# Routed expert blocks: token rows moved by indirect DMA through DRAM in place of one-hot matmuls, and a bias selector of 128 rows

## The chip, the core and the metric

The kernel runs on one core of a Trainium2 chip, as one launch. The metric is the device time of that launch in microseconds (us). The time before is 3126.76 us, the median of 3 runs (3126.7 to 3131.03).

## The reference, cut to what matters

Six layers run in a row on 512 token rows of width 512. The change touches the last one, a transformer layer with 8 experts, of which each token uses 2:

```python
tok = x.reshape(-1, d)                               # 512 tokens, d = 512
probs = softmax(tok @ gate_w.T + gate_b)
topv, topi = top_k(probs, 2);  topv = topv / topv.sum(-1, keepdims=True)
combine = zeros_like(probs).at[arange(n)[:, None], topi].set(topv)
for e in range(8):                                   # hidden width 2048
    h = relu(tok @ w1[e].T + b1[e]) @ w2[e].T + b2[e]
    moe_out = moe_out + combine[:, e:e + 1] * h
return _ln(x + moe_out, ln2_g, ln2_b)
```

## The kernel before, in words

The five engines run hand-written instruction streams, each in its own order, held together by semaphores. A wait holds everything behind it on the same engine. SP issues all DMAs on one queue.

**Slots and blocks.** The last layer (functions `moe_*`, tensors `F_*`) sorts the 1024 (token, expert) pairs into 15 blocks (`MB`) of 128 slots, so that every block belongs to one expert. A block is worked in 4 steps (`NFB`), one for each 512 columns of the hidden width, so there are 60 steps (`MS`). For step n, PE runs in `moe_tensor`: `up(n)` (one bias matmul at L2179, then 12 matmuls at L2182), `turn(n-1)` (4 transposes of the hidden values, L2193), `down(n-2)` (12 matmuls at L2206, summed over the 4 steps of a block in the bank `Y_BANK`).

**Weights.** Each step needs 1024 KB of w1 and 1024 KB of w2. SP loads them into two buffers each (`F_raw`, `weights` at L1865). Every weight is split into a high part (ACT, `upper`, L1976) and the rest (DVE, `lower`, L2332), and each product is summed from three matmuls. A buffer is loaded anew when `lower` has read it. ACT also does the relu of `up` (L2032) and the high part of the turned hidden values (L2037); DVE does their rest (L2456).

**Rows into blocks and back.** For every block GpSimd (POOL) writes a one-hot matrix `F_slots` of tokens by slots (L1922, L1926) and a selector of the block's bias row (`chosen`, L1910, 64 rows: high parts of b1 in rows 0 to 7, the rest in rows 32 to 39). PE multiplies the tokens by it (`gather`, L2158, for two blocks at a time), transposes it (L2145), and computes the gate weight of every slot (L2150). When a block is done, ACT and DVE scale its rows by the gate weights and split them (L2018, L2448), and PE multiplies them back to the tokens (`scatter`, L2217), on top of the b2 term, in four banks that hold the result until the end. The table `G_USES` lists after which step each of these pieces runs.

**Ahead of the loop** DVE computes the top two experts and each pair's slot (`F_slot_of`, L2404 and L2405). **Behind it** DVE adds the four banks to the tokens (L2461), normalises (from L2305 on), and SP writes the output (L1885).

Of the kernel before, what the change touches and what calls it, by code (L numbers as in the profile page):

```python
# [10 lines left out]
I32 = mybir.dt.int32  # L11
# [57 lines left out]
def build(nc, a, out):  # L69

    top = ExitStack()
    with top:
# [1644 lines left out]
        PAIRS = -(-MB // 2)  # L1717
        U_BANK, T_BANK, Y_BANK, G_BANK = 4, 5, 6, 7
        G_USES = [(-1, x, 0, f) for x in (0, 1) for f in (0, 1)]
        for j_ in range(PAIRS):  # L1720
            G_USES.append((8 * j_, "slots", 2 * j_, 0))
            G_USES.append((8 * j_ + 1, "weights", j_, 0))
            if j_ + 1 < PAIRS:
                G_USES += [(8 * j_ + 2, 0, j_ + 1, 0), (8 * j_ + 3, 0, j_ + 1, 1)]
            if 2 * j_ + 1 < MB:
                G_USES.append((8 * j_ + 4, "slots", 2 * j_ + 1, 0))
            if j_ + 1 < PAIRS:
                G_USES += [(8 * j_ + 5, 1, j_ + 1, 0), (8 * j_ + 6, 1, j_ + 1, 1)]
        G_BY_ACT = [kind in (0, "slots") for _, kind, _, _ in G_USES]

        def g_index(kind, j, f=0):

            return next(i for i, u in enumerate(G_USES) if u[1:] == (kind, j, f))

        def g_out(n):

            by = G_BY_ACT[n]
            return ("g_act" if by else "g_dve"), sum(x == by for x in G_BY_ACT[:n + 1])

        def g_bank(n):  # L1740

            return (U_BANK, T_BANK, Y_BANK, G_BANK)[n] if n < 4 else G_BANK

        def blocks_of(j):
            return min(2, MB - 2 * j)

        def moe_alloc(st):
# [6 lines left out]
            m.x = [sb(f"tok_{x}", [P, NT, D], F32R) for x in ("hi", "lo")]  # L1754
# [24 lines left out]
            m.lat = sb("slot_in_block", [P, MB, 2 * NT])  # L1779
# [3 lines left out]
            m.esel = sb("expert_select", [P, MB, ME])  # L1783
            m.ws = sb("slot_weights", [P, 16])
            m.wtmp = sb("slot_weights_all", [P, ME])
# [23 lines left out]
            with ExitStack() as part:  # L1809
                m.xg = [[sb(f"block_in{j}_{x}", [P, KC, 2 * P], F32R, stack=part) for x in ("hi", "lo")] for j in range(2)]  # L1810
                m.whi = [sb(f"w{j}_hi", [P, 2, FB * D], F32R, stack=part) for j in range(2)]
                m.wlo = [sb(f"w{j}_lo", [P, 2, FB * D], F32R, stack=part) for j in range(2)]
                with ExitStack() as early:
                    m.b1r = sb("b1_row", [2 * 32, FF], stack=early)
# [796 lines left out]
```

## Time and profile before

| | us |
|---|---|
| median of 3 runs | 3126.76 |
| the profiled execution, its own time | 3127.31 |
| its span, first to last instruction | 3125.5 |
| PE busy in the span | 2838.5 (91%) |
| the 60 steps, first bias matmul to last down matmul | 2628.87 to 3103.55 |

The profile is one execution. Its views name an instruction by engine, source line and tensors. A busy share alone does not tell the bound: what counts is which engine has no idle time in a stretch, and what the others wait for there. Matmuls overlap, so what one costs is the distance between two starts and not its duration.

### The profile page before, as it was taken

The page shows a single profiled execution, that of the slowest core. Times are in us where ns is not written, and L with a number is a line of the kernel's source. Part 1 is how long each engine was busy: PE and PEld are TensorE (multiplying, and loading weights), DVE is VectorE, ACT ScalarE, POOL GpSimd, SP SyncE. Part 2 cuts the span into 40 slices and gives each one's busy share as a digit, 9 for nine tenths or more (in the row PEclk, how much of TensorE's full clock was granted, in tenths as well). Part 3 has the DMA queues.
Part 4 walks back from the last instruction along what each step waited for, and adds up shares of the span by engine and source line. Part 5 has one row for each costly group of instructions (what it writes and reads, how often), then busy time and mean ns, then how long its engine had stood idle before and what let it go on. Part 6 is the DMA issues. An engine that isn't in the chain of part 4 may idle for free.

```text
span 3125.5 us, 47289 instructions
## 1 busy us (share of the span) xinstructions
PE 2838.5 (91%) x19210; PEld 2128.3 (68%) x19210; DVE 1547.5 (50%) x2295; ACT 1421.9 (45%) x1968; POOL 434.8 (14%) x329
## 2 busy tenths in 40 slices
PE   8999999999979697999999999989667867999997
PEld 5787787778757484878787888864222325778775
DVE  4423532442256543334423442346998174777666
ACT  3544654564444303334433443334443243666664
POOL 1000000000000001000000000000886204334310
PEclk9999999999999898999999999999888996999999
DMA  3101100110011303001101110010000203777774
GB/s 143 43 1 43 44 30 14 43 43 1 14 63 41 110 1 139 21 23 44 43 10 34 44 43 1 14 70 22 23 0 0 103 3 121 271 268 268 260 261 153
DMA packets 65306, 224.75 MB, mean 72 GB/s; under 512 B 8872, under 2 KB 9512, under 8 KB 54992
## 3 DMA queue, kind: packets, MB, share of 16 engines
q1 hardware_dynamic: 65120, 221.98, 19.9%
q8 instruction: 152, 2.49, 0.3%
q14 instruction: 34, 0.28, 0.0%
HBM read 219.80 MB, written 2.16 MB: 71 GB/s over the span
## 4 chain that ended last, share of the span: by engine, by line
PE 75%; DVE 13%; issue 5%; ACT 5%; DMA 1%; POOL 1%; DVEq 0%; SPq 0%; ACTq 0%; POOLq 0%
PE banks L496 19%; PE banks L484 15%; PE banks L2182 6%; PE banks L2206 5%; PE banks L504 5%; PE banks L539 5%; DVE banks L1688 3%; PE banks L864 2%; PE banks L554 2%; PE banks L1138 2%; DVE E_weighed L1697 1%; DVE A_ctx_lo L641 1%; PE banks L442 1%; PE banks L2158 1%; PE banks L1181 1%
## 5 line engine op out<-in xcount | busy, mean ns | idle before, releaser
L670 DVE TENSOR_REDUCE A_maxima<-A_probs 128x1 f32<-128x402 f32 (+1 forms) x192 | 128.5, 704 | 417.6 <-ACT A_probs L333 415.9
L2332 DVE TENSOR_TENSOR F_w_lo<-F_raw,F_w_hi 128x2048 fp32r<-128x2048 f32 x120 | 276.2, 2307 | 96.9 <-ACT F_w_hi L1976 96.6
L668 DVE CUSTOM_DVE_ANT_0 D_probs<-banks,D_score_bias 128x402 f32<-128x402 f32 (+1 forms) x192 | 131.4, 712 | 384.5 <-PE banks L504 298.5
L1976 ACT ACTIVATE F_w_hi<-F_raw 128x2048 fp32r<-128x2048 f32 x120 | 228.4, 1917 | 17.3 <-PE banks L2105 17.3
L1600 PE MATMUL banks<-E_weighed,ident 128*128 128x512 f32 x256 | 145.5, 719 | 69.5 <-POOL E_weighed L1450 51.1
L484 PE MATMUL banks<-A_ctx_hi,A_wk_hi 128*128 128x402 f32 x512 | 190.8, 373 | 1.2 <-DVE A_queriesT L700 1.2
L484 PE MATMUL banks<-D_ctx_hi,D_wk_hi 128*128 128x402 f32 x512 | 189.7, 370 | 0.0
L484 PE MATMUL banks<-A_ctx_hi,A_wk_lo 128*128 128x402 f32 x512 | 178.2, 348 | 0.0
L484 PE MATMUL banks<-D_ctx_hi,D_wk_lo 128*128 128x402 f32 x512 | 177.4, 346 | 0.0
L484 PE MATMUL banks<-A_ctx_lo,A_wk_hi 128*128 128x402 f32 x512 | 177.2, 346 | 0.0
L484 PE MATMUL banks<-D_ctx_lo,D_wk_hi 128*128 128x402 f32 x512 | 176.3, 344 | 0.0
L496 PE MATMUL banks<-A_wv_hi,A_ctx_hi 128*128 128x512 f32 (+1 forms) x416 | 166.2, 399 | 0.0
L496 PE MATMUL banks<-D_wv_hi,D_ctx_hi 128*128 128x512 f32 (+1 forms) x416 | 166.2, 399 | 0.0
L315 ACT ACTIVATE D_values<-banks 128x512 f32<-128x512 f32 (+1 forms) x104 | 62.1, 597 | 225.9 <-PE banks L496 225.9
L1600 PEld LDWEIGHTS banks<-E_weighed,ident 128*128 128x128 f32 x256 | 55.0, 226 | 160.1 <-POOL E_weighed L1450 65.1
L496 PE MATMUL banks<-A_wv_hi,A_ctx_lo 128*128 128x512 f32 (+1 forms) x416 | 163.9, 394 | 0.0
L496 PE MATMUL banks<-D_wv_hi,D_ctx_lo 128*128 128x512 f32 (+1 forms) x416 | 163.9, 394 | 0.0
L496 PE MATMUL banks<-A_wv_lo,A_ctx_hi 128*128 128x512 f32 (+1 forms) x416 | 163.7, 394 | 0.0
L496 PE MATMUL banks<-D_wv_lo,D_ctx_hi 128*128 128x512 f32 (+1 forms) x416 | 163.7, 394 | 0.0
L315 ACT ACTIVATE A_values<-banks 128x512 f32<-128x512 f32 (+1 forms) x104 | 62.1, 597 | 222.9 <-PE banks L496 222.9
L1458 POOL TENSOR_TENSOR E_drives<-E_w_in_x,E_B_and_C 128x1024 f32<-128x1024 f32 x64 | 148.3, 2352 | 94.1 <-DVE E_B_and_C L1647 94.1
L308 ACT ACTIVATE D_keysT<-banks,D_biases 128x402 f32<-128x402 f32 x128 | 75.7, 591 | 181.6 <-PE banks L484 181.6
(430 smaller groups left out, 6506.1 us busy)
## 6 DMA issues: line engine op xcount, KB each, us to landing
F_raw<-in_F_w_dram SPq DMA_DIRECT2D x120, 1024.0 KB, 4.9
A_ctx_raw<-in_ctx_dram SPq DMA_DIRECT2D x32, 804.0 KB, 4.4
D_ctx_raw<-in_ctx_dram SPq DMA_DIRECT2D x32, 804.0 KB, 4.4
C_w_raw<-in_C_w_qkv_dram SPq DMA_DIRECT2D x4, 1536.0 KB, 7.4
F_w_in<-in_F_w_in_dram SPq DMA_DIRECT2D x1, 3072.0 KB, 10.0
C_w_o<-in_C_w_o_dram SPq DMA_DIRECT2D x1, 2048.0 KB, 11.0
E_w_in_x<-in_E_w_in_dram SPq DMA_DIRECT2D x1, 2048.0 KB, 8.1
E_w_in_gate<-in_E_w_in_dram SPq DMA_DIRECT2D x1, 2048.0 KB, 13.3
```

Of the source, the lines that this page charges most:

```text
L484: last = pe.matmul(PB[:, z, 0:TQ], m.wk[w][:, k, g * P:(g + 1) * P], x[:, k, c * TQ:(c + 1) * TQ], start=(k == 0 and w == 0 and x is m.hi) ...
L496: last = pe.matmul(PB[0:r, z, :], x[:, k, c * P:c * P + r], m.wv[w][:, k, :], start=(n == 0), stop=(n == 3 * KC - 1))
L504: return pe.matmul(PB[:, S_BANK + 2 * j + c % 2, 0:TQ], m.qblk[r, g, :], m.kT[r, c * TQ:(c + 1) * TQ], start=True, stop=True)
L539: last = pe.transpose(PB[0:r, z, c % 4 * P:(c % 4 + 1) * P], m.p[:, j, c * P:c * P + r], ident[:])
L668: ins = dve.tensor_tensor_reduce(dst, src, side, 1.0, NEG, ALU.add, ALU.max, mx)
L670: ins = dve.tensor_reduce(mx, m.p[:, j, t0:t0 + n], AX.X, ALU.max)
L1458: pool.tensor_tensor(m.dr[:, q % NB], at(m.du, c).unsqueeze(1).to_broadcast([P, SU, N]), m.bc[:, q * SU:(q + 1) * SU, :], ALU.mult).then_i ...
L1600: last = pe.matmul(PB[:, par, :], ident[:], m.wh[:, q % NB, j, :], start=False, stop=(q == NU - 1 and j == SU - 1))
L1976: act.activation(m.whi[j][:, n % 2, :], m.raw[j][:, n % 2, :], ACT.Copy).then_inc(s[f"w{j + 1}_hi"], 1)
L2182: last = pe.matmul(PB[:, U_BANK, :], m.xg[j % 2][x][:, k, o * P:(o + 1) * P], w[0][:, n % 2, k * FB * P:(k + 1) * FB * P], start=False, st ...
L2206: last = pe.matmul(PB[:, Y_BANK, :], m.h[x][:, n % 2, c * P:(c + 1) * P], w[1][:, n % 2, c * D:(c + 1) * D], start=(q == 0 and c == 0 and ...
L2332: dve.tensor_tensor(m.wlo[j][:, n % 2, :], m.raw[j][:, n % 2, :], m.whi[j][:, n % 2, :].bitcast(F32), ALU.subtract).then_inc(s[f"w{j + 1}_ ...
```

## The change

Token rows no longer pass PE on their way into the blocks and back. The slot numbers are cast to integers (`F_row_of`), and GpSimd issues 8 indirect DMAs that write the 512 token rows, each to its two slots, into a DRAM tensor `slot_rows_in` of 1920 rows. That tensor is zeroed before, by one DMA of 1920 rows near the layer's start. SP loads each block's 128 rows as a plain tile; PE transposes it (4 transposes, `block_turned`), ACT and DVE split it from the bank (`block_T`). A finished block is copied by ACT unscaled to a tile (`rows_out`), and SP stores it to `slot_rows_out`. After the last block GpSimd issues 8 indirect DMAs that fetch each token's two rows into `F_hold`, and DVE multiplies them by the gate weights and adds them (`add_back`). The b2 term is added to the tokens at step 2 (`add_rest`). The tensors of the one-hot matrices, the matmuls with them, the split of the tokens (L2003, L2355), the split of the block output and the slot weights are gone. The bias selector and the split bias have 128 rows, the added ones zero. The choice of the experts of blocks 8 to 14 stands behind the slot numbers instead of ahead of them.

```diff
@@ moe_sync
+            sp.wait_ge(s["zeroed"], 1)
+            sp.dma_start(m.x_rows.rearrange("(i p) d -> p i d", p=P), m.t1[:, 0:1, :].to_broadcast([P, MB, D]))\
+              .then_inc(s["x_zero"], 16)
+            def block_in(i):
+                if i >= 2:
+                    sp.wait_ge(s["x_full"], i - 1)
+                sp.dma_start(m.xb[:, i % 2, :], m.x_rows[i * P:(i + 1) * P, :]).then_inc(s[f"block_{i % 2}"], 16)
+            def block_out(i):
+                sp.wait_ge(s["y_out"], i + 1)
+                sp.dma_start(m.y_rows[i * P:(i + 1) * P, :], m.yb[:, i % 2, :]).then_inc(s[f"y_stored_{i % 2}"], 16)
             for n in range(MS):
+                if n == 1:
+                    sp.wait_ge(s["x_in"], 2 * NT * 16)
+                    block_in(0)
+                    block_in(1)
+                if n >= 2 and (n + 6) % 4 == 0 and (n + 6) // 4 < MB:
+                    block_in((n + 6) // 4)
+                if n >= 7 and (n - 7) % 4 == 0:
+                    block_out((n - 7) // 4)
@@ moe_gpsimd
+            pool.memset(m.t1[:, 0, :], 0.0).then_inc(s["zeroed"], 1)
+            pool.wait_ge(s["slots_known"], 1)
+            pool.wait_ge(s["x_zero"], 16)
+            for c in range(2 * NT):
+                pool.indirect_dma_start(m.x_rows, bass.IndirectOffsetOnAxis(m.ai[:, c:c + 1].bitcast(U32), 0), m.t1[:, c % NT, :], None)\
+                    .then_inc(s["x_in"], 16)
-                pool.tensor_scalar(m.bsel[0:64, i % 2, :], m.ef[0:64, i:i + 1].to_broadcast([64, P]), m.part[0:64, 1:2], None,
+                pool.tensor_scalar(m.bsel[:, i % 2, :], m.ef[:, i:i + 1].to_broadcast([P, P]), m.part[:, 1:2], None,
                                    ALU.is_equal).then_inc(s["bias_on"], 1)
+            for i in range(MB):
+                chosen(i)
+            pool.wait_ge(s["y_stored_0"], 16 * ((ROWS_OUT + 1) // 2))
+            pool.wait_ge(s["y_stored_1"], 16 * (ROWS_OUT // 2))
+            for t in range(NT):
+                for k in range(2):
+                    c = k * NT + t
+                    pool.indirect_dma_start(m.hold[:, k, t, :], None, m.y_rows, bass.IndirectOffsetOnAxis(m.ai[:, c:c + 1].bitcast(U32), 0))\
+                        .then_inc(s[f"y_back_{t}"], 16)
@@ moe_scalar
+            def rows_out(i):
+                act.wait_ge(s["down_full"], NFB * (i + 1))
+                if i >= 2:
+                    act.wait_ge(s[f"y_stored_{i % 2}"], 16 * (i // 2))
+                act.activation(m.yb[:, i % 2, :], PB[:, Y_BANK, :], ACT.Copy).then_inc(s["y_out"], 1)
@@ moe_vector
+            def block_T(i):
+                dve.wait_ge(s["x_hi"], i + 1)
+                if i >= 2:
+                    dve.wait_ge(s["up_full"], NFB * (i - 1))
+                hi, lo = (x[:].rearrange("p k n -> p (k n)") for x in m.xg[i % 2])
+                dve.tensor_tensor(lo, PB[:, G_BANK, :], hi.bitcast(F32), ALU.subtract).then_inc(s["x_lo"], 1)
+            def add_back(t):
+                for k in range(2):
+                    if k == 0:
+                        dve.wait_ge(s[f"y_back_{t}"], 32)
+                    if k:
+                        dve.wait_ge(s["y_added"], 2 * t + 1)
+                    dve.scalar_tensor_tensor(m.t1[:, t, :], m.hold[:, k, t, :], m.wt[:, k * NT + t:k * NT + t + 1],
+                                             m.t1[:, t, :], ALU.mult, ALU.add).then_inc(s["y_added"], 1)
```

On PE, behind the last down matmuls of a step, the kernel before has at the busiest places the following (`F_slots,F_tok_hi` is a gather, `F_slots_T` a scatter; the scatter's other 6 matmuls and then the next step's bias follow):

```order
L2206 MATMUL banks<-F_w_hi,F_hidden_T_lo 128x512
L2206 MATMUL banks<-F_w_lo,F_hidden_T_hi 128x512
L2158 MATMUL banks<-F_slots,F_tok_hi 128x256 x8
L2217 MATMUL banks<-F_block_out_hi,F_slots_T 128x512
L2217 MATMUL banks<-F_block_out_lo,F_slots_T 128x512
```

The changed kernel has once in four steps, between the down matmuls and the bias matmul (`F_b_split,F_bias_select`), the transposes of the next block's rows, and in the other steps nothing:

```order
L2166 MATMUL banks<-F_w_hi,F_hidden_T_lo 128x512
L2166 MATMUL banks<-F_w_lo,F_hidden_T_hi 128x512
L2122 MATMUL banks<-ident,F_rows_in 128x128 x4
L2139 MATMUL banks<-F_b_split,F_bias_select 128x512
L2142 MATMUL banks<-F_w_hi,F_block_in_hi 128x512
```

So gather, slot transposes, slot weights and scatter are gone from PE, and 4 transposes a block have come.

On POOL the kernel before has, from the memset of the bias rows on (two blocks shown, the pattern goes on to the last block):

```order
L1902 MEMSET F_b_row 64x2048
L1922 ISA
L1922 TENSOR_SCALAR F_slots<-F_lane,F_slot_in_block 128x128 x4
L1922 TENSOR_SCALAR F_slots_second<-F_lane,F_slot_in_block 128x128 x4
L1926 TENSOR_TENSOR F_slots<-F_slots,F_slots_second 128x4x128
L1922 TENSOR_SCALAR F_slots<-F_lane,F_slot_in_block 128x128 x4
L1922 TENSOR_SCALAR F_slots_second<-F_lane,F_slot_in_block 128x128 x4
L1926 TENSOR_TENSOR F_slots<-F_slots,F_slots_second 128x4x128
L1910 TENSOR_SCALAR F_bias_select<-F_expert_of,F_partition 64x128 x2
```

and in the changed kernel this is all that is left to the end of the program:

```order
L1902 MEMSET F_b_row 128x2048
L1907 DMA slot_rows_in<-F_tok,F_row_of 1920x512 x8
L1915 ISA
L1915 TENSOR_SCALAR F_bias_select<-F_expert_of,F_partition 128x128 x15
L1926 DMA F_hold<-slot_rows_out,F_row_of 128x512 x8
```

The 8 indirect stores stand ahead of the loop, the 8 indirect loads behind it, and inside the loop POOL has the 15 selectors alone.

## Rows read from the trace of the kernel before

**Rows 1.** Busy time by stretch: us, engines (instructions), granted PE clock, DMA share, GB/s

```profile
2629.00:3089.00 460.00, 459.66 (x2200) 365.93 (x2200) 324.82 (x233) 299.74 (x276) 149.56 (x122) 0.99 0.73 263
2860.00:2868.00 8.00, 8.00 (x42) 6.74 (x41) 6.89 (x7) 5.56 (x5) 0.00 (x0) 1.00 0.99 372
2456.00:2462.00 6.00, 6.00 (x15) 2.65 (x16) 0.75 (x1) 0.00 (x0) 1.69 (x2) 1.00 0.89 348
```

**Rows 2.** Chain that ended last, up matmuls of single steps: start, us, what

```profile
2629.34 2.97 PE banks L2182 x12
...
2781.04 2.94 PE banks L2182 x12
...
2788.05 2.95 PE banks L2182 x12
...
2804.92 2.92 PE banks L2182 x12
...
2811.46 2.92 PE banks L2182 x12
...
3089.15 2.92 PE banks L2182 x12
```

**Rows 3.** Timeline of one step without routing work, with the idle time before

```profile
2805.18 0.39 PE L2182 MATMUL banks<-F_w_hi,F_block_in_lo 128*128 128x512 f32 x1
...
2807.45 0.39 PE L2182 MATMUL banks<-F_w_lo,F_block_in_hi 128*128 128x512 f32 x1
...
2808.85 3.73 ACT L1976 ACTIVATE F_w_hi<-F_raw 128x2048 fp32r<-128x2048 f32 x2
...
2810.64 0.39 PE L2206 MATMUL banks<-F_w_lo,F_hidden_T_hi 128*128 128x512 f32 x1
2810.80 2.29 DVE L2332 TENSOR_TENSOR F_w_lo<-F_raw,F_w_hi 128x2048 fp32r<-128x2048 f32 x1 [1.11 <-ACT F_w_hi L1976]
2810.96 0.18 PEld L2179 LDWEIGHTS banks<-F_b_split,F_bias_select 64*128 64x128 f32 x1 [0.35 <-issue]
...
2811.39 0.19 PEld L2182 LDWEIGHTS banks<-F_w_hi,F_block_in_hi 128*128 128x128 f32 x1 [0.25 <-issue]
...
2811.72 0.39 PE L2182 MATMUL banks<-F_w_hi,F_block_in_lo 128*128 128x512 f32 x1
```

**Rows 4.** One tensor's view, the weight buffers over the loop: time to landing

```profile
DMA to landing us min/median/max: 4.5/4.9/8.3
```

**Rows 5.** Timeline from the gate to the first step

```profile
2591.29 0.23 ACT L2005 ACTIVATE F_gate_probs<-F_gate_probs 128x32 f32<-128x32 f32 x1 [2.14 <-DVE F_gate_probs L2352]
...
2593.71 0.18 DVE L2358 TENSOR_REDUCE F_gate_scalars<-F_gate_probs 128x4 f32<-128x32 f32 x1
...
2607.21 0.17 DVE L2405 TENSOR_REDUCE F_slot_of<-F_positions 128x4 f32<-128x32 f32 x1
...
2607.89 4.59 POOL L1922 TENSOR_SCALAR F_slots<-F_lane,F_slot_in_block 128x128 fp32r<-128x128 f32 x4 [33.52 <-DVE F_slot_in_block L2406]
...
2608.57 2.29 DVE L2415 TENSOR_TENSOR F_b_split<-F_b_row,F_b_split 32x2048 fp32r<-32x2048 f32 x1
2612.46 2.32 POOL L1922 TENSOR_SCALAR F_slots_second<-F_lane,F_slot_in_block 128x128 f32<-128x128 f32 x4
...
2628.87 0.47 PE L2179 MATMUL banks<-F_b_split,F_bias_select 64*128 64x512 f32 x1 [0.94 <-issue]
```

**Rows 6.** Groups by line on POOL: busy us, mean ns of one, idle before

```profile
L1899 POOL TENSOR_TENSOR x_rows<-x_rows,F_rows 128x512 f32<-128x512 f32 x4 | 4.9, 1273 | 0.0
```

**Rows 7.** DMA issues of the last stretch: count, KB each, us to landing

```profile
out_dram<-x_rows SPq DMA_DIRECT2D x8, 128.0 KB, 2.4
```

**Rows 8.** Timeline behind the last step

```profile
3103.15 0.39 PE L2206 MATMUL banks<-F_w_lo,F_hidden_T_hi 128*128 128x512 f32 x1
...
3107.27 2.48 DVE L2461 TENSOR_TENSOR F_tok<-banks,F_tok 128x512 f32<-128x512 f32 x4 [2.23 <-PE banks L2217]
3109.79 2.47 DVE L2305 BATCH_NORM_STATS2 F_stats<-F_tok 128x6 f32<-128x512 f32 x4
```

More of the change, by code:

```diff
@@ L1713, in build, with turned_in @@
             pass
-        PAIRS = -(-MB // 2)
         U_BANK, T_BANK, Y_BANK, G_BANK = 4, 5, 6, 7
[L1719 to L1745, printed above, removed]
+        ROWS_OUT = MB
+        def turned_in(n):
+            return [i for i in range(1, MB) if 4 * (i - 1) + 1 == n]
         def moe_alloc(st):
@@ L2001, in moe_scalar @@
                 act.activation(m.HT[:, k, :], PB[:, k, :], ACT.Copy).then_inc(s["tok_cols"], 1)
-            for t in range(NT):
-                act.activation(m.x[0][:, t, :], m.t1[:, t, :], ACT.Copy).then_inc(s["tok_hi"], 1)
             act.wait_ge(s["gate_chain"], 3)
@@ L2162, in moe_tensor, with block_turned @@
-            for u in range(4):
-                gather(u)
+                pe.matmul(PB[:, t, :], m.combT[:, t, :], m.b2[:], start=True, stop=True).then_inc(s["b2_full"], 1)
+            def block_turned(i):
+                pe.wait_ge(s[f"block_{i % 2}"], 16 * (i // 2 + 1))
+                if i:
+                    pe.wait_ge(s["x_lo"], i)
+                for k in range(KC):
+                    last = pe.transpose(PB[:, G_BANK, k * P:(k + 1) * P], m.xb[:, i % 2, k * P:(k + 1) * P], ident[:])
+                last.then_inc(s["x_full"], 1)
@@ L2209, in down @@
                 last.then_inc(s["down_full"], 1)
-            def scatter(i):
-                pe.wait_ge(s["y_lo"], i + 1)
-                pe.wait_ge(s["g_act"], g_out(g_index("slots", i))[1])
-                for t in range(NT):
-                    for x in range(2):
-                        last = pe.matmul(PB[:, t, :], m.back[:, i % 2, t * P:(t + 1) * P], m.y[x][:],
-                                         start=False, stop=(i == MB - 1 and x == 1))
-                last.then_inc(s["scattered"], 1)
-            for n in range(MS + 3):
+            for n in range(MS + 2):
                 if n < MS:
@@ L2225, in moe_tensor @@
                     turn(n - 1)
-                if 2 <= n <= MS + 1:
+                if n >= 2:
                     down(n - 2)
-                for u, (step, *_) in enumerate(G_USES):
-                    if step == n:
-                        gather(u)
-                if n >= 6 and (n - 6) % NFB == 0:
-                    scatter((n - 6) // NFB)
+                for i in turned_in(n):
+                    block_turned(i)
         GATE_STEPS = 14
@@ L2450, in moe_vector @@
+            block_T(0)
+            dve.wait_ge(s["x_in"], 2 * NT * 16)
+            for n in range(MS + 3):
+                for i in turned_in(n - 1):
+                    block_T(i)
+                if n == 2:
+                    dve.wait_ge(s["b2_full"], NT)
+                    for t in range(NT):
+                        add_rest(t)
+                    dve.wait_ge(s["moe_added"], NT)
                 if n + 1 < MS:
```

182 lines of the change are left out of this document (46 added, 136 removed).

## The prediction

> **What bounds the kernel now.** First comes the busy time by stretch [rows 1]: over the 460 us of the expert loop PE is busy for 459.66, DVE for 324.82, ACT for 299.74, and the DMA engines for 0.73 of the time at 263 GB/s. No other engine comes near, so the loop is worth what PE's stream is worth. PE's chain [rows 2] gives the steps: from the first step's up (2629.34) to the last one's (3089.15) are 459.81 us for 59 steps, 7.79 us each. A step without routing work takes 6.54 (2804.92 to 2811.46), so 1.25 us a step, 74 us in all, are gather, slot transposes, slot weights and scatter, PE's slow moments among them. The timeline inside such a step [rows 3] shows a second loss. Ten starts in a row, 2805.18 to 2807.45, stand 0.227 us apart. Across the 64-row bias matmul this breaks: its weight load sits idle 0.35 us and the next one 0.25, and from the last down (2810.64) to the second matmul of the next up (2811.72) go 1.08 us for three starts. Ahead of the loop and behind it the order of single steps counts [rows 5, 8]; there nothing overlaps, and every new DMA is paid in full.
>
> **The loop.** The bias matmul with 128 rows has the same form as the up matmuls. I take it to run at their pace: three starts are 0.68 us in place of 1.08, 0.40 saved a step, and a bare step falls to 6.14. If the break came from something else, the gain is nothing. The routing work leaves PE, and 4 transposes a block come in. Their nearest row is a step with 4 slot transposes behind it: 2781.04 to 2788.05 is 7.01 [rows 2], 0.47 above the bare step. So 59 x 6.14 + 14 x 0.47 = 362.3 + 6.6 = 368.9. The first up then follows small transposes alone and not a gather that had PE busy; at half the clock its 2.97 us [rows 2] can grow by as much again, so add 3.0. At step 2 DVE adds the b2 banks to the tokens, 4 adds as in 2.48 us [rows 8], ahead of the low half of a weight that PE needs; about 0.5 us of that is covered, so add 2.0. Loop: 373.9, against 459.8, gives **-85.9**.
>
> What hides the rest: ACT and DVE have at most 299.74 / 59 = 5.1 and 324.82 / 59 = 5.5 us of work a step [rows 1], and lose more than they gain (a block now needs two ACT copies and one DVE subtraction of a bank, and before two more of each). The order holds too: a w2 low half starts at 2810.80 and ends at 2813.09 [rows 3], and in the shorter step the down that reads it would start at 2810.64 + 0.23 + 2.96 + 0.35 = 2814.2, with 1.1 us to spare. With that cover gone, what is late is added to every step. On SP, the new block loads and stores stand in front of weight loads. The store of block i waits for ACT's copy, which stands ahead of the weight split whose low half the next load on SP waits for anyway; the block load waits for transposes some 7 steps back. Both cost SP issue time alone. POOL's selectors wait for an up two blocks back and are needed a block later. The memset and the zeroing DMA at the layer's start are ready 100 us before use, and no first load stands behind them but the first weights, which are needed late: nothing.
>
> **Ahead of the loop.** Without the split of the tokens the step at 2593.71 can follow the exponential (2591.29 + 0.23) at once, about 2.1 us earlier [rows 5]. Four small steps move behind the slot numbers and one comes in, 0.2 us each: 0.6 earlier. The slots, known at 2607.4, are then known at 2604.7. Then come 8 indirect stores on POOL. No indirect DMA is in the trace. The nearest rows: POOL's selector writing takes 2.32 / 4 = 0.58 us alone [rows 5], its op over the same 128x512 tile 1.27 [rows 6], and the four that were held up 4.59 / 4 = 1.15 [rows 5]. I take 1.27, the row with the same tile, as POOL's time for one, with 0.5 and 3 as bounds, since a list of addresses may cost less or more than a pass over the tile. 8 x 1.27 = 10.2, then landing as a 128 KB store does, 2.4 [rows 7]; a plain load of the block 2.4; the transposes, slowly, 0.9; ACT's copy 0.6 and DVE's 0.7; hops 0.2. The first bias matmul starts at 2604.7 + 17.4 = 2622.1 in place of 2628.87: **-6.8**. Here the new wait is SP's for all 8 stores; behind it stand the loads of w1 for step 3 and w2 for step 1, which have two steps of time.
>
> **Behind the loop.** Before, 2.69 us of adds follow the scatter, and the statistics start 6.24 us after the last down (3103.55 to 3109.79) [rows 8]. Now: ACT's copy 0.6, the block's store 2.4 [rows 7], 8 indirect loads 10.2, landing 2.4, two multiply-adds of 0.75, hops 0.4: 17.5. **+11.3**. What follows is the same.
>
> **Sum.** -85.9 - 6.8 + 11.3 = -81.4. The profiled execution took 3127.31 (its span 3125.5), which is 0.6 above the median of 3126.76. 3127.3 - 81.4 = 3045.9, so **3046 us**.
>
> **A rule against it.** Two POOL groups of the same work take 4.59 and 2.32 us, and the longer one runs while DVE subtracts two tiles in SBUF for 2.29 us (2608.57) [rows 5]: POOL stood still for just that long. The same subtraction now falls into the 8 indirect stores, and DVE's multiply-adds, which read two SBUF tiles, fall into the last 6 of the 8 indirect loads. The Trainium skill ("SBUF — State Buffer", section "Who interferes with whom") says that DVE and GpSimd share a port pair under an exclusive lock, and that descriptors for a GpSimd DMA starve while it is held. The trace agrees for POOL's arithmetic; whether making addresses is held in the same way, no row shows.
>
> **The rivals.**
> 1. *POOL is held by DVE while it makes addresses.* +2.3 ahead of the loop, and up to 6 x 0.75 = 4.5 behind it: 3052.7. For it speak the 4.59 us [rows 5]; against it, that a tail that waits for data leaves DVE idle most of the time.
> 2. *DMA becomes the bound of the loop.* A block moves 8 x 1.05 + 2 x 0.26 = 8.91 MB. PE's 4 x 6.14 + 0.47 = 25.0 us need 356 GB/s. Eight us in the loop show 372 at a share of 0.99, and six us before it 348 [rows 1]. At 348 a block takes 25.6 us: + 0.6 x 15 = 9, 3055. At 327, as a guess for reads and writes mixed, 27.2: +33, 3079. Against it: loads landed in 4.9 us (8.3 at most) [rows 4], and with a step of 6.14 a load may take about 8 before its buffer is late.
> 3. *The bias matmul keeps its gap* (the change doesn't do there what it says): 59 x 0.40 = 23.6 back, 3069.5. Against it: no other matmul in the step has such an idle weight load.
> 4. *Slower: POOL's price for one indirect DMA.* It enters 16 times, 8 ahead of the loop and 8 behind it, and nothing covers either. At 3 us the time is 3046 + 16 x 1.73 = 3074. The gain is used up at 1.27 + 81.4 / 16 = 6.4 us each; at 8, 62 ns for each of 128 rows, it is 3154. For it: 128 addresses and their lists may be made one by one. Against it: POOL's rows on 128 partitions all lie at 0.6 to 1.3.
>
> **How the numbers follow.** Forecast (3030 to 3062, the first rival in it with 0.12): 0.64. DMA bound: 0.14, 3050 to 3085. The gap kept: 0.06, 3065 to 3080. POOL at 2.5 to 6.2 us an indirect DMA: 0.11, 3066 to 3125. POOL above 6.4: 0.05. Low end: indirect DMAs at 0.5 us take 16 x 0.77 = 12.3 off, 3034, and less clock loss 3 more, so 3030. High end: 3085 holds the DMA bound, the kept gap and POOL up to 3.7 us, and leaves out some 0.13; below 3030 I leave 0.03. A measurement of this kernel tells 0.2%, some 6 us, from no change. Faster than that: 0.94; within it, POOL between 6.0 and 6.7 us: 0.01; slower: 0.05.
>
> **What would show it.** Right: steps of about 6.15 us with PE busy all through and no idle ahead of the bias weight load, granted clock near 1.00, 8 POOL DMAs ahead of the first up and 8 behind the last down at 1 to 1.5 us each, the first up about 2622, about 17 us from the last down to the statistics. Wrong: PE waiting for low halves of weights while those wait for loads (rival 2), an idle bias load (rival 3), POOL DMAs of several us (rival 4), gaps in POOL's DMAs of the length of DVE's subtractions (rival 1).

## The result and the profile of the changed kernel

| | before, us | changed, us |
|---|---|---|
| median of 4 runs each, on one chip | 3128.49 (3126.7 to 3131.03) | 3049.44 (3047.97 to 3050.52) |
| ratio of the times, 95% interval | | 0.9746 [0.9730, 0.9763] |
| the profiled execution, its own time | 3127.31 | 3049.91 |

The changed kernel is faster by 79 us, where 81 were forecast (3046 us; 3030 to 3085). The two profiled executions differ by 77.4. Where these came from, with the marks at which the pieces are cut:

| piece | before | changed | difference | predicted |
|---|---|---|---|---|
| all that lies ahead of the layer's output projection (its first matmul starts at) | 2558.48 | 2562.44 | +4.0 | 0 |
| output projection to the first bias matmul | 70.39 | 66.04 | -4.35 | -6.8 |
| first bias matmul to the last step's up | 460.28 | 371.71 | -88.6 | -85.9 |
| last step's up to the statistics | 20.64 | 32.17 | +11.5 | +11.3 |

The first line of the table is no effect that the change can be shown to have: among the executions profiled for the experiments below, whose code up to there is that of the changed kernel, this matmul starts anywhere between 2556.15 and 2565.33. What set it in each was not followed up. Inside the layer the sum is -81.4, as predicted, but that it agrees to the last digit is luck: the gain in the loop was put 2.7 us too low, the gain ahead of it 2.5 too high, and the two misses cancel.

Busy time by stretch (us, then busy us and instructions of PE, weight loads, DVE, ACT, POOL, then granted PE clock, DMA share, GB/s), to be read against [rows 1]:

```profile
2629.00:3000.00 371.00, 366.59 (x1740) 301.97 (x1739) 308.49 (x193) 289.29 (x262) 20.21 (x13) 0.99 0.96 344
2700.00:2800.00 100.00, 100.00 (x481) 82.81 (x480) 84.19 (x53) 79.38 (x73) 6.40 (x4) 1.00 0.99 356
```

PE is still busy all the time in the middle of the loop, at the granted clock of 1.00 (2.4 GHz). But the DMA engines, at a share of 0.73 over the loop before, now stand at 0.96 over the loop and at 0.99 in its middle. Two resources reach their end at once; the experiments have to say which of them sets the pace.

The chain that ended last (start, us, what), in four stretches: the row numbers to the first up, the start-up of the loop, steps in the middle, the end:

```profile
2608.41 0.18 DVE F_row_of L2345
...
2608.68 0.82 issue
2609.50 1.18 POOL slot_rows_in L1907
...
2610.99 2.71 POOL slot_rows_in L1907
...
2614.01 0.97 POOL slot_rows_in L1907
...
2620.37 2.74 DMA slot_rows_in<-F_tok,F_row_of
...
2623.13 2.62 DMA F_rows_in<-slot_rows_in
...
2625.80 1.13 PE banks L2122 x4
...
2629.24 4.72 PE banks L2142 x12
...
2643.75 2.49 DVE F_tok L2381 x4
...
2646.26 2.30 DVE F_w_lo L2281
...
2705.39 2.72 PE banks L2142 x12
...
2711.53 2.72 PE banks L2142 x12
...
2718.12 2.75 PE banks L2142 x12
...
2768.21 2.75 PE banks L2142 x12
...
2823.50 9.29 DMA F_raw<-in_F_w_dram
...
3000.19 2.72 PE banks L2142 x12
...
3015.04 2.01 DMA slot_rows_out<-F_rows_out
...
3017.82 1.06 POOL F_hold L1926
...
3027.19 3.69 DMA F_hold<-slot_rows_out,F_row_of
...
3032.36 2.46 DVE F_stats L2253 x4
```

- *Ahead of the loop.* POOL issues 8 indirect stores. Six behind the second stand 1.27 us apart (0.97 of making addresses and 0.30 of issue), which is the price that the prediction took. The second takes 2.71. The last store lands 2.74 us after its start, the block's load takes 2.62, the transposes 1.13 at half the clock.
- *Start-up.* The first up takes 4.72 us in place of 2.72. DVE's adds at step 2 (2.49) stand ahead of a low half of a weight (2646.26) that PE waits for.
- *The middle.* A bare step is 2711.53 - 2705.39 = 6.14 us, as predicted; two blocks take 2768.21 - 2718.12 = 50.09, one 25.05, which is 4 x 6.14 and 0.49 for the 4 transposes (0.47 predicted). In one place PE does wait for a load: it lands 9.29 us after its start (2823.50), and two steps take 6.87 and 6.63 us where the same steps of the other blocks take 6.14 and 6.50, 0.86 more in all.
- *The end.* The last down ends at 3014.39, the statistics start at 3032.36: 17.97 us, against 6.24 before [rows 8] and 17.5 predicted.

The timeline (start, us, engine, line, operation, matrix rows and columns, shapes, idle time before) shows the bias matmul inside a bare step and, further down, POOL and DVE behind the last step:

```profile
2710.92 0.39 PE L2166 MATMUL banks<-F_w_lo,F_hidden_T_hi 128*128 128x512 f32 x1
...
2711.14 0.39 PE L2139 MATMUL banks<-F_b_split,F_bias_select 128*128 128x512 f32 x1
2711.15 0.19 PEld L2142 LDWEIGHTS banks<-F_w_hi,F_block_in_hi 128*128 128x128 f32 x1
...
2711.60 0.39 PE L2142 MATMUL banks<-F_w_hi,F_block_in_lo 128*128 128x512 f32 x1
...
3022.81 1.54 DVE L2376 SCALAR_TENSOR_TENSOR F_tok<-F_hold,F_weight_of,F_tok 128x512 f32<-128x512 f32 x2 [11.51 <-DMA F_hold<-slot_rows_out,F_row_of]
3022.93 1.45 POOL L1926 DMA_INDIRECT F_hold<-slot_rows_out,F_row_of  x1 [0.30 <-issue]
...
3025.93 0.95 POOL L1926 DMA_INDIRECT F_hold<-slot_rows_out,F_row_of  x1 [0.30 <-issue]
```

From the last down to the second matmul of the next up go 2711.60 - 2710.92 = 0.68 us, where [rows 3] had 1.08; no weight load sits idle. Behind the loop one of the 8 indirect loads, the fifth, takes 1.45 in place of 0.95: it begins 0.12 us after DVE's first multiply-add, which takes 0.75 and reads two SBUF tiles, and ends 0.82 behind it. The seventh (3025.93) also ends 0.82 behind a multiply-add, but it began when only 0.14 us of that was left, and takes its 0.95.

### The profile page after: what moved, and what is told of

It is laid out like the page before. It is cut to its first block, busy times and chain, and to the rows that moved or that the text cites. A ratio compares the mean times of both kernels' runs of the same rounds, so it can differ in the third digit from the quotient of the medians.

```text
span 3048.1 us, 46095 instructions
## 1 busy us (share of the span) xinstructions
PE 2738.9 (90%) x18714; PEld 2059.6 (68%) x18714; DVE 1532.5 (50%) x2254; ACT 1408.3 (46%) x1948; POOL 303.4 (10%) x211
## 4 chain that ended last, share of the span: by engine, by line
PE 72%; DVE 14%; issue 5%; ACT 5%; DMA 2%; POOL 1%; DVEq 0%; SPq 0%; ACTq 0%; POOLq 0%
PE banks L496 19%; PE banks L484 15%; PE banks L2142 5%; PE banks L504 5%; PE banks L2166 5%; PE banks L539 5%; DVE banks L1688 4%; PE banks L864 2%; PE banks L554 2%; PE banks L1138 2%; DVE E_weighed L1697 1%; DVE A_ctx_lo L641 1%; PE banks L442 1%; PE banks L1181 1%; PE banks L2037 1%
```

## The experiments

Every run stands beside runs of the kernel before on the same chip (medians 3129.98, 3131.51, 3131.38 and 3131.06 in the four groups). Since the time ahead of the layer moves by several us from one execution to the next, a difference of 2 to 4 us is read inside the layer, from marks of the profile, and the median stands beside it. The theory at the start: PE's stream sets the loop, the bias matmul's 64 rows cost 0.40 us a step, POOL's addresses are paid in full at both ends, and DVE holds POOL there.

### The bias selector alone, in the kernel before

```diff
...
-                m.b1s = sb("b1_split", [2 * 32, FF], F32R, stack=part)
+                m.b1s = sb("b1_split", [P, FF], F32R, stack=part)
...
-                pool.tensor_scalar(m.bsel[0:64, i % 2, :], m.ef[0:64, i:i + 1].to_broadcast([64, P]), m.part[0:64, 1:2], None,
+                pool.tensor_scalar(m.bsel[:, i % 2, :], m.ef[:, i:i + 1].to_broadcast([P, P]), m.part[:, 1:2], None,
...
-                pe.matmul(PB[:, U_BANK, :], m.bsel[0:64, i % 2, :], m.b1s[:, q * FB * P:(q + 1) * FB * P], start=True, stop=False)
+                pe.matmul(PB[:, U_BANK, :], m.bsel[:, i % 2, :], m.b1s[:, q * FB * P:(q + 1) * FB * P], start=True, stop=False)
...
```

> The kernel before with one part of the change alone: selector and split bias of 128 rows, the one-hot routing kept. Theory: the break around the bias matmul comes from its 64 rows between matmuls of 128. Then a bare step falls from 6.54 to 6.14 us and the whole by 59 x 0.40 = 23.6, 3128.5 to about 3105; the idle 0.35 us ahead of the bias weight load and the 0.25 behind it vanish. Rival: the break comes with the start of a new accumulation or with the wait for the low half of the weight; then the step stays at 6.54 and the time at 3128.

Measured: 3105.72 us (3101.12 to 3107.61), ratio 0.9917 [0.9897, 0.9937], 24.3 us less. Two bias matmuls around a bare step in the timeline of this run:

```profile
2800.38 0.39 PE L2179 MATMUL banks<-F_b_split,F_bias_select 128*128 128x512 f32 x1
2806.52 0.39 PE L2179 MATMUL banks<-F_b_split,F_bias_select 128*128 128x512 f32 x1
```

6.14 us, with the routing work still in the loop around it. From the first bias matmul to the last one this profile shows 436.31 us against 459.78 before, 23.5 less. The break came from the 64 rows. The Trainium skill ("TensorEngine Tiling (Array Packing)", section "Tiling Modes") says that a change of tiling mode drains the array; these runs agree, with 0.40 us for one 64-row matmul among 128-row ones. They do not show what happens inside PE.

### The bias selector back to 64 rows, in the changed kernel

```diff
-                pool.tensor_scalar(m.bsel[:, i % 2, :], m.ef[:, i:i + 1].to_broadcast([P, P]), m.part[:, 1:2], None,
+                pool.tensor_scalar(m.bsel[0:64, i % 2, :], m.ef[0:64, i:i + 1].to_broadcast([64, P]), m.part[0:64, 1:2], None,
...
-                pe.matmul(PB[:, U_BANK, :], m.bsel[:, i % 2, :], m.b1s[:, q * FB * P:(q + 1) * FB * P], start=True, stop=False)
+                pe.matmul(PB[:, U_BANK, :], m.bsel[0:64, i % 2, :], m.b1s[0:64, q * FB * P:(q + 1) * FB * P], start=True, stop=False)
```

> The changed kernel with this one part undone: selector and split bias of 64 rows in the bias matmul, the rest as changed. Theory (PE sets the loop): 59 x 0.40 = 23.6 us come back, 3049.4 to about 3073, bare steps of 6.54, and the DMA rate in the loop falls from 356 to about 335 GB/s. Rival (the loop of the changed kernel stands as much on DMA as on PE): part of the gap is hidden behind transfers that PE had waited for anyway, and less than 15 us come back, below 3064.

Measured: 3075.86 us (3069.0 to 3079.64), ratio 0.9825 [0.9801, 0.9848], 26.4 us more than the changed kernel. From the first bias matmul to the last one the profile shows 394.79 us against 371.32: 23.5 more, as expected. A block in the middle takes 26.66 us for 25.05, 0.40 a step. The same stretch as above, by busy time:

```profile
2700.00:2800.00 100.00, 100.00 (x450) 76.90 (x449) 80.42 (x49) 74.02 (x67) 4.77 (x4) 1.00 0.94 334
```

PE sets the pace at both step lengths, and the DMA rate follows it (334 and 356 GB/s). The change is thus two changes that add up: about 24 us from the selector, and the rest of the 79, some 54 (3129.98 - 3075.86), from the routing work that left PE, with both ends of the loop already paid for.

### Two of three products: what comes next behind PE

The edit stands in `up` and `down` alike.

```diff
-                    for x, w in ((0, m.whi), (1, m.whi), (0, m.wlo)):
+                    for x, w in ((0, m.whi), (0, m.wlo)):
```

> The changed kernel with the product of the low activations and the high weights left out of every step: 8 matmuls of 24 less, 8 x 0.227 = 1.8 us of PE a step, every load kept. It asks what is next behind PE. Theory (DMA is nearly as much the bound): a block still moves 8.91 MB, which at 372 GB/s takes 24.0 us in place of 25.0, so the loop falls by 15 x 1.0 = 15 us at most, to 3034, PE idle between steps and waiting for low halves that wait for loads. Rival (DMA has room to spare): the step falls to DVE's 5.2 us, the loop by 59 x 0.93 = 55, to 2995.

Measured: 3026.27 us (3025.08 to 3028.2), ratio 0.967 [0.9652, 0.9687], 23 us less than the changed kernel. The profiled executions differ by 24.8, of which 6.3 lie ahead of the output projection (2556.15 here). From the first bias matmul to the last block's store go 368.23 us against 386.56, 18.3 less, of which the last two downs, with 4 matmuls less each, can be 1.8. That leaves 16.5 for the loop, near the 15 that the theory gave as the most; its 3034 was missed by 8 us, since the 6.3 and the 1.8 come on top. The step does not fall to DVE's 5.2. By busy time, and a piece of the chain:

```profile
2700.00:2800.00 100.00, 84.41 (x378) 62.31 (x377) 88.99 (x56) 84.14 (x78) 3.00 (x4) 1.00 1.01 376
```

```profile
2686.61 7.82 DMA F_raw<-in_F_w_dram
...
2694.45 1.92 ACT F_w_hi L1971
...
2696.40 2.31 DVE F_w_lo L2281
...
2698.72 7.41 DMA F_raw<-in_F_w_dram
```

PE has gaps now, the DMA share is 1.01 at 376 GB/s, and the chain goes round load, high half, low half, next load into the same buffer, with no PE in it. Loads land in 7.3 us in the middle of this loop, in 5.8 in the changed kernel. At 376 GB/s a block of 8.91 MB takes 23.7 us, and the changed kernel's 25.05 is only 1.35 above it. Rival 2 of the prediction was that near, and as long as a block moves as many bytes at this rate, all further work saved on PE is worth about 15 x 1.35 = 20 us.

### DVE's split of the bias behind the 8 stores

```diff
-            dve.wait_ge(s["b1_split"], 1)
-            dve.tensor_tensor(m.b1s[32:64, :], m.b1r[32:64, :], m.b1s[32:64, :].bitcast(F32), ALU.subtract)\
-               .then_inc(s["b1_split"], 2)
...
-            block_T(0)
             dve.wait_ge(s["x_in"], 2 * NT * 16)
+            dve.wait_ge(s["b1_split"], 1)
+            dve.tensor_tensor(m.b1s[32:64, :], m.b1r[32:64, :], m.b1s[32:64, :].bitcast(F32), ALU.subtract)\
+               .then_inc(s["b1_split"], 2)
+            block_T(0)
```

> The changed kernel with DVE's subtraction for the split bias (2.28 us, two SBUF tiles) moved behind the wait for the 8 indirect stores. Theory (POOL is held by that subtraction): all 8 stores on POOL then stand 1.27 us apart, none takes the 2.71 of the second one now; the first bias matmul comes 1.7 us sooner after the first store, and the time falls by 1.7 to about 3047.7. Rival (the second store is slow for another reason, such as a first use or the queue): the second store keeps 2.7 us and the time stays at 3049.4.

Measured: 3047.12 us (3045.5 to 3048.05), ratio 0.9733 [0.9715, 0.975], 2.3 us less than the changed kernel. From the first store's start to the first bias matmul: 2626.21 - 2608.96 = 17.25 us against 18.98, 1.73 less. From the first matmul of the output projection to the statistics 1.3 us of that are left (468.6 for 469.9): the first step is 0.7 shorter, but the fourth takes 7.88 in place of 6.30. The granted clock falls to 0.50 in it (2647.00 to 2648.50), behind 2.30 us of idle time; behind the same 2.30 us the changed kernel's profile shows 1.00. The second store, from the timeline:

```profile
2608.96 1.19 POOL L1907 DMA_INDIRECT slot_rows_in<-F_tok,F_row_of  x1 [30.85 <-DVEq L2346]
2610.45 0.98 POOL L1907 DMA_INDIRECT slot_rows_in<-F_tok,F_row_of  x1 [0.30 <-issue]
```

### A dose: subtractions and reductions beside the stores

```diff
...
             dve.tensor_tensor(m.b1s[32:64, :], m.b1r[32:64, :], m.b1s[32:64, :].bitcast(F32), ALU.subtract)\
                .then_inc(s["b1_split"], 2)
+            dve.tensor_reduce(m.sc[32:64, 0, 4:5], m.b1r[32:64, :], AX.X, ALU.max).then_inc(s["b1_split"], 1)
+            dve.tensor_tensor(m.wlo[1][32:64, 0, :], m.b1r[32:64, :], m.b1r[32:64, :], ALU.subtract).then_inc(s["b1_split"], 1)
+            dve.tensor_reduce(m.sc[32:64, 1, 4:5], m.b1r[32:64, :], AX.X, ALU.max).then_inc(s["b1_split"], 1)
+            dve.tensor_tensor(m.wlo[1][32:64, 1, :], m.b1r[32:64, :], m.b1r[32:64, :], ALU.subtract).then_inc(s["b1_split"], 1)
```

> The changed kernel with four more operations on DVE behind the split of the bias, while POOL issues its 8 stores: a reduction (one SBUF input), a subtraction of two SBUF tiles, a reduction, a subtraction, all over 32 x 2048, their results unused. Theory (POOL stands still while DVE reads two SBUF tiles): each of the three subtractions costs POOL 1.74 us as the one does now (2.71 in place of 0.97), the two reductions nothing; the last store starts 2 x 1.7 = 3.5 us later against the first one, 14.4 in place of 10.9, and the whole takes about 3053. Rival (any long DVE work holds POOL): reductions cost it too, and the last store starts about 7 us later, 3056. Second rival (the second store is slow by itself): 10.9 stays, 3049.

The timeline of DVE and POOL in this run:

```profile
2604.18 2.28 DVE L2358 TENSOR_TENSOR F_b_split<-F_b_row,F_b_split 32x2048 fp32r<-32x2048 f32 x1
...
2604.61 2.71 POOL L1907 DMA_INDIRECT slot_rows_in<-F_tok,F_row_of  x1 [0.30 <-issue]
2606.39 2.27 DVE L2360 TENSOR_REDUCE F_gate_scalars<-F_b_row 32x1 f32<-32x2048 f32 x1
2607.62 0.97 POOL L1907 DMA_INDIRECT slot_rows_in<-F_tok,F_row_of  x1 [0.30 <-issue]
2608.58 2.27 DVE L2361 TENSOR_TENSOR F_w_lo<-F_b_row 32x2048 fp32r<-32x2048 f32 x1
2608.90 2.80 POOL L1907 DMA_INDIRECT slot_rows_in<-F_tok,F_row_of  x1 [0.30 <-issue]
...
2612.98 2.27 DVE L2363 TENSOR_TENSOR F_w_lo<-F_b_row 32x2048 fp32r<-32x2048 f32 x1
2613.28 2.81 POOL L1907 DMA_INDIRECT slot_rows_in<-F_tok,F_row_of  x1 [0.30 <-issue]
```

Each store that begins inside a subtraction ends 0.85 us after that subtraction (2604.18 + 2.28 = 2606.46; 2604.61 + 2.71 = 2607.32); each that begins inside a reduction of the same length takes 0.97. The last store starts 14.56 us after the first (14.4 expected, 10.87 in the changed kernel), and the first bias matmul comes 69.52 us after the output projection's start in place of 66.04, 3.5 later. The median, 3050.28 us (3046.79 to 3052.66; 3053 expected), ratio 0.9744 [0.9729, 0.9759], is too blurred to show these 3.5 us. Both rivals fall by the lines of the timeline.

### Plain stores beside a subtraction

```diff
...
+            for c in range(2 * NT):
+                pool.dma_start(m.spare[c * P:(c + 1) * P, :], m.t1[:, c % NT, :]).then_inc(s["spare"], 16)
             pool.wait_ge(s["experts"], 1)
...
+            for c in range(5):
+                dve.tensor_reduce(m.sc[32:64, c % NT, 4 + c // NT:5 + c // NT], m.b1r[32:64, :], AX.X, ALU.max).then_inc(s["b1_split"], 1)
+            dve.tensor_tensor(m.wlo[1][32:64, 0, :], m.b1r[32:64, :], m.b1r[32:64, :], ALU.subtract).then_inc(s["b1_split"], 1)
...
```

> The changed kernel with 8 plain stores of 128 rows to a spare tensor issued by POOL behind its 8 indirect ones, and on DVE, behind the split of the bias, five reductions, a subtraction of two SBUF tiles, a reduction and a subtraction, results unused, so that both subtractions fall into the plain stores. It asks what is held. Theory (POOL is held when it reads the list of rows from SBUF): plain stores, which have no list, all keep one length, under 1.3 us, beside a subtraction too. Rival (making addresses is held whatever the list): two of the plain stores take some 1.7 us longer than the rest, as the indirect ones did.

One profiled execution, 3052.11 us. The 8 plain stores take 4.37 us in a row, 0.55 each. Of the two subtractions only the first met them:

```profile
2621.03 4.37 POOL L1911 DMA_DIRECT2D spare_rows<-F_tok  x8
...
2623.41 2.27 DVE L2365 TENSOR_TENSOR F_w_lo<-F_b_row 32x2048 fp32r<-32x2048 f32 x1
```

The groups of POOL by line (count, busy us, mean ns of one, idle), ahead of 2623.41 and from there on, one store counted in both:

```profile
L1911 POOL DMA_DIRECT2D spare_rows<-F_tok x5 | 2.8, 560 | 0.0
...
L1911 POOL DMA_DIRECT2D spare_rows<-F_tok x4 | 2.1, 542 | 0.0
```

So a plain store of the same rows, which has no list to read, is not held. The Trainium skill ("SBUF — State Buffer", section "Who interferes with whom") says that a DVE instruction with two SBUF inputs contends with a GpSimd instruction that reads SBUF, and that one with at most one SBUF input, outside the two-port modes, does not. The indirect DMAs here agree: a subtraction (2.71 us) and a multiply-add (1.45) hold one, a reduction does not (0.97). That it is the reading of the row list that waits fits these rows, but is argued, since no row shows POOL's inner steps. One rival is left as well: the reduction writes one element a row where the subtraction writes 2048, and no run separates what DVE reads from what it writes.

### Twice the indirect stores

```diff
...
+            for c in range(2 * NT):
+                pool.indirect_dma_start(m.spare, bass.IndirectOffsetOnAxis(m.ai[:, c:c + 1].bitcast(U32), 0), m.t1[:, c % NT, :], None)\
+                    .then_inc(s["spare"], 16)
             for c in range(2 * NT):
                 pool.indirect_dma_start(m.x_rows, bass.IndirectOffsetOnAxis(m.ai[:, c:c + 1].bitcast(U32), 0), m.t1[:, c % NT, :], None)\
                     .then_inc(s["x_in"], 16)
...
```

> The changed kernel with 8 more indirect stores of the same rows, by the same slot numbers, to a spare tensor in DRAM, ahead of the 8 real ones; the extra copy is not read. It doubles the disputed cost. Theory (POOL makes one list of addresses in 1.27 us, and nothing covers it): 8 x 1.27 = 10.2 us more, 3049.4 to about 3060, first block and first up later by as much. Rival (landing and the round trips set it, and POOL's issue is covered): less than 3 us more, below 3052.

Measured: 3060.96 us (3055.01 to 3063.49), ratio 0.9774 [0.9756, 0.9793], 11.5 us more than the changed kernel. From the first store's start to the first bias matmul: 29.27 us against 18.98, 10.3 more. Nothing covers POOL's price ahead of the loop.

### The adds of the b2 banks at steps 8 to 14

```diff
-                if n == 2:
+                if 8 <= n < 8 + 2 * NT and n % 2 == 0:
                     dve.wait_ge(s["b2_full"], NT)
-                    for t in range(NT):
-                        add_rest(t)
-                    dve.wait_ge(s["moe_added"], NT)
+                    add_rest((n - 8) // 2)
+                    dve.wait_ge(s["moe_added"], (n - 8) // 2 + 1)
```

> The changed kernel with the four adds of the b2 banks to the tokens taken from step 2 to steps 8, 10, 12 and 14, one each. Theory (at step 2 they stand ahead of a low half of a weight that PE waits for, and in the middle of the loop DVE has 0.97 us a step to spare for 0.62): the third step's start-up stall, 9.8 us from its first bias matmul to the next one's in place of 6.2, shrinks by about 2 to 2.5, the loop by as much, 3049.4 to about 3047. Rival (PE waits there for loads): no change, 3049.

Measured: 3045.45 us (3042.84 to 3047.18), ratio 0.9726 [0.9712, 0.9739], 4.0 us less. The third step falls from 9.83 to 7.34 us, by just the 2.49 that the adds take; at steps 8 to 14 they cost nothing that the steps show (6.13 to 6.50, as without them). In the profile the loop is 3.5 us shorter (367.82 for 371.32); 2.49 of that are the adds, and 0.86 the wait for a load, which this execution does not have.

### Matmuls that keep PE going: too many, then with the other edits, then fitted

The added matmuls multiply by the identity into a bank that is not read.

```diff
+            for _ in range(5):
+                pe.matmul(PB[:, T_BANK, :], ident[:], m.HT[:, 0, :], start=True, stop=True)
             pe.wait_ge(s["ct_done"], 1)
             for t in range(NT):
                 pe.matmul(PB[:, t, :], m.combT[:, t, :], m.b2[:], start=True, stop=True).then_inc(s["b2_full"], 1)
+            for _ in range(16):
+                pe.matmul(PB[:, T_BANK, :], ident[:], m.HT[:, 0, :], start=True, stop=True)
```

> The changed kernel with 5 matmuls ahead of the b2 matmuls and 16 behind them whose results are unused, so that PE works on to the first block's transposes. Theory (the granted clock of 0.50 from 2608 to 2632 comes from PE's idle time there): it is granted 1.00 before the first up, whose 4.72 us become 2.8; transposes 1.11 become 0.55, hence 2.5 us less, 3049.4 to about 3047. Rival (the clock stays at 0.50 all the same): the 16 matmuls take 0.86 each, end at about 2632 and hold the first up by 4 us or more: 3053 to 3057.

> The changed kernel with all three: the split of the bias behind the stores, the adds of the b2 banks at steps 8 to 14, the unused matmuls ahead of the first up. If the three are independent: 1.7 + 2.2 + 2.5 = 6.4 us less than the changed kernel, about 3043. If the first up then waits for a load or for a low half in their place, less than 4 us: above 3045.

Measured: 3050.57 us (3048.03 to 3051.74), ratio 0.9741 [0.9728, 0.9755], for the first, and 3051.37 (3046.73 to 3053.31), ratio 0.9739 [0.9726, 0.9752], for all three edits together: no gain. The first lies between the numbers of its two theories; the second lies above 3045, as its alternative has it, but not because the first up waits for a load or a low half. From the first kernel's timeline:

```profile
2615.03 15.70 PE L2118 MATMUL banks<-F_cols,ident 128*128 128x512 f32 x32
...
2630.56 0.60 PE L2126 MATMUL banks<-ident,F_rows_in 128*128 128x128 f32 x4
```

The clock came: the first step takes 4.01 us in place of 6.25, the transposes 0.60 in place of 1.11. But each of the 16 is two instructions of 0.49 us, and they held the first block's transposes until 2630.56; the first bias matmul came 70.94 us after the output projection's start in place of 66.04. The right mechanism with a wrong size ate its own gain. So the number was fitted: 7 in place of 16, all three edits in.

> The three edits together again, with 7 unused matmuls in place of 16 behind the b2 matmuls. At the granted clock that the run with 16 showed behind the b2 matmuls they take about 7 us and end 1 us ahead of the landing of the first block. Theory: then nothing is held up, and 1.7 (split) + 2.5 (adds) + 2.5 (first two ups) + 0.5 (transposes) = 7.2 us less than the changed kernel, about 3042; the first bias matmul 16.7 us behind the first store's start, and 366.5 us from there to the last step's. Rival (in the idle time before the transposes the clock falls again): 4 us less, 3045.

Measured: 3041.05 us (3038.18 to 3043.62), ratio 0.9715 [0.97, 0.9729], 8.4 us less than the changed kernel; from the first matmul of the output projection to the statistics the profile shows 464.1 us for 469.9, 5.9 less where 7.2 were expected. The first bias matmul comes 16.79 us after the first store's start (16.7 expected), and from there to the last one go 367.65 (366.5 expected). But in the timeline the clock falls again inside the first up:

```profile
2626.38 0.63 PE L2146 MATMUL banks<-F_w_hi,F_block_in_lo 128*128 128x512 f32 x1
2626.81 0.63 PE L2146 MATMUL banks<-F_w_lo,F_block_in_hi 128*128 128x512 f32 x1
```

Starts 0.23 us apart become 0.43 apart, and the step takes 5.59. PE had been idle 1.57 us behind the transposes. The clock was also down inside the 7 added matmuls, which take 7.97 us where 14 starts 0.43 apart would take 6.2, and there PE had no idle time:

```profile
2616.00:2618.00 2.00, 2.00 (x4) 0.71 (x3) 0.00 (x0) 0.00 (x0) 1.70 (x2) 0.50 0.63 244
```

What brought that first fall stays open; it stands in the run with 16 too (0.50 at 2617). The last run fills the gap behind the transposes:

```diff
             block_turned(0)
+            for _ in range(2):
+                pe.matmul(PB[:, T_BANK, :], ident[:], m.HT[:, 0, :], start=True, stop=True)
```

> The run with 7 unused matmuls and two more of them behind the transposes of the first block, where PE is idle for 1.57 us while ACT and DVE split the block. With the 7 alone the clock is granted at 1.00 for the transposes and falls to 0.50 inside the first up, 0.9 us after its start, which then takes 4.4 us. Theory (PE's idle time behind the transposes brings the fall): the first up stays at 1.00 and takes 2.8 us, 1.6 less, about 3039.5. Rival (the idle time ahead of the transposes, or the matmuls' kind, brings it): the fall stays, the time too, 3041.

Measured: 3037.83 us (3036.16 to 3041.31), ratio 0.9703 [0.969, 0.9717]. The first step takes 3.97 us, and the stretch of its up shows the full clock:

```profile
2622.00:2626.00 4.00, 3.22 (x15) 2.40 (x14) 2.29 (x1) 1.64 (x3) 0.00 (x0) 1.00 0.00 0
```

The granted clock is 1.00 there. So filling the gap keeps the clock in this kernel. But the gap alone does not bring the fall, as the timeline of the run with 16 shows:

```profile
2632.73 0.47 PE L2143 MATMUL banks<-F_b_split,F_bias_select 128*128 128x512 f32 x1 [1.57 <-ACT F_block_in_hi L1978]
```

The same 1.57 us stand there ahead of the first up, and the granted clock is 1.00 from 2630 to 2640; PE had worked for 15.70 us on the added matmuls just before, where the run with 7 has 7.97. What decides stays open. By the medians this version beats both kernels, by 11.6 us the changed one and by 93 the one before; from the output projection to the statistics its profile shows 7.5 us less than the changed kernel's (462.4 for 469.9).

## Why the prediction was right, and where not

**What bounds the kernel.** PE's stream did set the loop and still does: a change of 0.40 us in PE's step moves the loop by 23.5 us, one way and the other. The bare step (6.14) and the transposes (0.49 for 0.47) came out as worked out.

**The bias matmul** was right as a mechanism and in size. Rival 3 is dead by two runs.

**The loop's sum** (373.9 predicted, 370.95 from first up to last) had three mis-sized terms:
- "59 x 6.14" took all steps for full ones. The first two have no down; from bias to bias the second takes 4.04. The term is 2 x 2.1 = 4.2 too high, 4.7 with the 4 transposes that the 4.04 hold and that the sum adds once more in 14 x 0.47. The loop before starts with a short step too: its second bias matmul stands 4.21 us behind the first (2628.87 in [rows 5]), so this was to be seen.

```profile
2633.08 0.47 PE L2179 MATMUL banks<-F_b_split,F_bias_select 64*128 64x512 f32 x1 [0.34 <-ACT F_hidden L2032]
```

- The cold clock, put at 3.0, is worth 2.3 (first step 6.25 against 3.97 in the last run).
- The adds at step 2, put at 2.0 because 0.5 would be covered, cost their whole 2.49: nothing covered them.
- Two waits were put at nothing: that of the third step, which takes 7.36 without the adds and with the clock at 1.00, some 1.2 more than a full step, and the 0.86 of the one late load in the middle. With them the terms add up to 371.1.

**Ahead of the loop** (-6.8 predicted, -4.35 measured). The step to the row numbers was right: 13.33 us from the exponential to their cast, against 16.09 before, 2.76 less where 2.7 were predicted. The step behind it was mis-sized, 17.4 predicted from there to the first bias matmul, 19.9 measured: 1.7 for the store that DVE held, which the prediction priced as rival 1 at 2.3 and left out of the sum; 1.0 for the hops, put at 0.2 in all and 1.2 in fact, 0.8 of them ahead of POOL's first store; 0.2 each for the load (2.62 for 2.4) and the transposes (1.13 for 0.9). Against that stand 0.7 us: the estimate held the last store's 1.27 twice, since a landing is counted from the store's start, but put the landing 0.3 too low (2.74 for 2.4), and the first store took 0.2 longer than the rest (1.18 for 0.97). The guess of 1.27 us for one indirect DMA, from a POOL operation over the same tile, met the pitch of 1.27 to the last digit; that was luck, as 0.97 of it is work and 0.30 issue, neither of which that row shows.

**Rival 1** was real: its evidence, the two POOL groups in [rows 5], carried over from arithmetic to indirect DMAs. Behind the loop its price was 0.5 and not up to 4.5. There the argument against it held: DVE had only short operations between long waits, and of the two loads that began inside one only the fifth was held for long. In other profiles the seventh is held a little as well (up to 1.23 us, in the run with the split behind the stores).

**Behind the loop** (+11.3 predicted, +11.5 measured) the sum was close, but by terms that cancel: the landing of the last load took 3.69 for 2.4 and the hops 0.8 for 0.4, nearly all of it ahead of POOL's first load; the store took 2.01 for 2.4, and the loads 9.4 for 10.2, from the first one's start to the last one's, as the last one's own time is in its landing. Copy (0.61) and multiply-adds (1.5) came as worked out. The 2.69 us of adds that the prediction names are 2.48 in [rows 8]; the sum does not use them.

**Rival 2** did not happen, but by a small margin. The loop asked for 356 GB/s and got it, and 376 were reached with a product left out; the 327 that the prediction guessed for its worst case rests on no row. Its argument, that the landing time leaves room, held: 5.8 us at the median against the 8 that it allowed. Where one load took 9.29, PE did wait.

**Rival 4**, the price of POOL's addresses, was the right mechanism to fear: doubling the stores costs 10.3 us in full. At 1.27 us the 16 of them take some 20 us; at 6.4 they would have taken all of the gain, by the prediction's sum.

## What to carry to other kernels

Work that leaves the bounding engine of a loop can come back at the ends of the loop, where nothing overlaps: here the ends, from the row numbers to the first matmul and from the last one to the statistics, take 19.9 and 18.0 us where the old routing took 21.5 and 6.2, against 89 us won in the loop. Look ahead to the next bound before more work is taken from PE: one run with a product left out showed that about 20 us is all that remains ahead of DMA here. And write down for every step of a loop whether it is a full one, and for every idle stretch of PE ahead of dense matmuls which clock they will start with.

## What was not expected of the hardware

- An indirect DMA on POOL that begins inside DVE's subtraction of two SBUF tiles ends 0.85 us behind it (2.71 to 2.81 us in place of 0.97). Beside a reduction of the same length it takes its 0.97, and a plain store beside the subtraction is not held either. Moving one 2.28 us operation brought the first bias matmul 1.7 us nearer to the first store.
- POOL issues a plain store of 128 rows of 2 KB in 0.55 us, an indirect one in 0.97 (1.27 apart).
- The clock fell to 0.50 inside the first up after 1.57 us without work on PE, although PE had worked from 2600 to 2623 with 0.2 us of idle time; two unused matmuls in that gap kept it at 1.00 and gave 1.6 us in the step. With 16 added matmuls ahead of it in place of 7, the same gap brought no fall, and 2.30 us of idle time ahead of the fourth step brought one in the run with the split behind the stores and none in the changed kernel.
- With one product left out, the loads and stores of the loop ran at 376 GB/s over 100 us, at a DMA share of 1.01.
